# Key-masked attention layers: stacked operands built by one-hot matmuls instead of a DRAM round trip

**Profiler page.** How to read it: one execution, slowest core, us unless ns; L and a number is a source line. 1 busy time by engine, 2 the same in 40 slices (tenths; PEclk the granted TensorE clock), 3 DMA queues, 4 the chain that set the end, 5 groups by cost and what they waited for, 6 DMA issues and landing times. The chain is left out here.

```text
span 613.6 us, 10571 instructions; the slowest of 8 cores (603.8 to 613.6 us)
## 1 busy us (share of the span) xinstructions
PE 485.4 (79%) x3568; PEld 384.6 (63%) x3568; DVE 397.4 (65%) x1010; ACT 302.4 (49%) x685; POOL 233.4 (38%) x314
## 2 busy tenths in 40 slices
PE   2889999999887999999767799997346884654756
PEld 2678988898776899899657644443232533633535
DVE  4779968779956977767735778852826615552225
ACT  2455647666446666567624347773200671102553
POOL 3358646565405866646900322110600045200250
PEclk9988999999999999989986899998575797676787
DMA  8811051111110111510005250000234300257000
GB/s 236 300 52 36 2 174 66 28 64 66 53 52 0 53 53 53 151 32 1 1 1 158 89 135 29 3 4 0 36 126 151 109 3 19 93 183 210 21 9 10
DMA packets 21929, 43.93 MB, mean 72 GB/s; under 512 B 3346, under 2 KB 11131, under 8 KB 21364
## 3 DMA queue, kind: packets, MB, share of 16 engines
q1 hardware_dynamic: 21820, 43.23, 22.8%
q10 hardware_dynamic: 56, 0.02, 0.0%
HBM read 34.98 MB, written 5.35 MB: 66 GB/s over the span
## 5 line engine op out<-in xcount | busy, mean ns | idle before, releaser
L417 POOL TENSOR_TENSOR probs<-probs,denom 128x512 f32<-128x512 f32 x64 | 66.8, 1043 | 76.8 <-DVE denom L794 76.5
L410 POOL TENSOR_TENSOR w_lo<-lent,w_hi 128x512 fp32r<-128x512 f32 x32 | 41.5, 1298 | 38.7 <-ACT w_hi L346 22.1
L783 DVE CUSTOM_DVE_ANT_0 junk<-bank,zeros,lk_logit 128x512 bf16<-128x512 f32 x64 | 47.6, 746 | 8.3 <-PE bank L35 3.1
L1521 DVE CUSTOM_DVE_ANT_0 l1masked<-bank,l1mask 128x512 f32<-128x512 f32 x64 | 41.3, 688 | 11.3 <-PE bank L1351 6.7
L564 PE MATMUL bank<-ident,probs 128*128 128x128 f32 x256 | 40.1, 280 | 10.2 <-POOL probs L417 10.2
L800 DVE TENSOR_TENSOR pt_lo<-bank,pt_hi 128x512 fp32r<-128x512 f32 x64 | 43.6, 681 | 6.9 <-ACT pt_hi L678 6.8
L667 ACT ACTIVATE probs<-bank,neg_max 128x512 f32<-128x512 f32 x64 | 44.0, 688 | 7.3 <-DVE neg_max L783 7.3
L678 ACT ACTIVATE pt_hi<-bank 128x512 fp32r<-128x512 f32 x64 | 38.2, 596 | 16.9 <-PE bank L564 16.9
L1466 ACT ACTIVATE l1pt<-bank 128x512 f32<-128x512 f32 x64 | 34.7, 595 | 15.3 <-PE bank L1382 14.8
L564 PEld LDWEIGHTS bank<-ident,probs 128*128 128x128 f32 x256 | 30.4, 143 | 17.9 <-POOL probs L417 13.8
L33 PE MATMUL bank<-pt_hi,v_hi 128*128 128x256 f32 x128 | 39.2, 306 | 0.0
(11 more groups left out here) (400 smaller groups left out, 1564.6 us busy)
## 6 DMA issues: line engine op xcount, KB each, us to landing
lent<-in_kv_dram SPq DMA_DIRECT2D x16, 512.0 KB, 3.8
fcraw<-in_wq_dram SPq DMA_DIRECT2D x10, 256.0 KB, 6.6
l3k_stack<-l_k_rows SPq DMA_DIRECT2D x8, 294.0 KB
lent<-in_lk_dram SPq DMA_DIRECT2D x2, 1024.0 KB, 9.5
wo_raw<-in_wo_dram SPq DMA_DIRECT2D x1, 2048.0 KB, 21.3
wo_raw<-in_wo_dram SPq DMA_DIRECT2D x8, 256.0 KB, 3.9
fcraw<-in_fc_dram SPq DMA_DIRECT2D x2, 1024.0 KB, 8.0
fcraw<-in_l_w_dram SPq DMA_DIRECT2D x2, 1024.0 KB, 6.5
```

The costliest lines, as they stand in the source:

```text
L410: pool.tensor_tensor(w_lo[:, p % 2, at:at + 2], raw, w_hi[:, p % 2, at:at + 2].bitcast(FP32), ALU.subtract).then_inc(w_split, 1)
L417: pool.tensor_tensor(probs[:, g % RING, :], probs[:, g % RING, :], denom[:, at].broadcast_to([P, S]), ALU.mult)\
L783: dve.tensor_tensor_reduce(out=junk[:, g % 2, :], in0=s_bank(g), in1=zeros[:].broadcast_to([P, S]), scale=-SC0, scalar=lk_logit[:, qt, h:h ...
L1521: dve.tensor_tensor_reduce(out=masked[:, n % 2:n % 2 + 1, :], in0=s_bank(n).rearrange("p (c k) -> p c k", c=1), in1=mask[:, qt:qt + 1, :], ...
```

**Timings so far.**

| | before |
|---|---|
| time, median of 3 runs | 616.6 us (615.21 to 616.95) |
| profiled execution, its own time | 615.44 us |
| its span (slowest of 8 cores) | 613.6 us (cores 603.8 to 613.6) |
| TensorE busy in matmuls | 485.4 us (79%) |
| VectorE / ScalarE / GpSimd busy | 397.4 / 302.4 / 233.4 us |
| l2's first projection matmul | at 430.01 us |
| l3's first transposes | at 514.60 us |
| last MLP's first transposes | at 598.36 us |

**Task.**

```python
# third layer (the kernel's l2): x 256 queries, 512 keys
a = layer_norm(audio_kv)
Q, K, V = hidden @ Wq.T, a @ Wk.T, a @ Wv.T          # 16 heads x 16
scores = where(mask, Q K^T * 0.25, -inf)
out = softmax(scores) @ V
x = hidden + tanh(gate) * (out @ Wo.T)
# fourth layer (the kernel's l3): 128 own queries per core, 768 keys = 512 context rows and 256 rows of x
h = concat([ctx, x]); q = x @ q_w + q_b; k, v = h @ kv_w + kv_b
attn = softmax(where(mask, q k^T / 16, -inf)) @ v
out = rmsnorm(attn @ out_w + out_b + x); out = gelu(out @ w1) @ w2 + x
```

**Patch.**

- Selectors: four one-hot matrices per part (`copies`) and a mask column are built once, on GpSimd during the second layer. A matmul with one of them moves the rows of four heads to their places, all parts of one product accumulate in one PSUM bank, and the mask row is added there by one more matmul; ScalarE copies the bank to `k_stack` or `q_stack` and adds the rows of ones as a bias. The DRAM arrays, their stores and loads, and GpSimd's clearing of `q_alone` and `k_stack` are gone.
- Scores, and transposed scores, take only the 49 or 51 rows of one head (at row 0 or 64), two heads in two banks one after the other, instead of 128 rows with a zero half.
- The layer's preparation is one list of jobs, in which projections, one-hot matmuls and scores are interleaved; values are projected earlier, and the stacks of groups 2 and 3 are made between the scores of groups 0 and 1. l3 projects its second half of the keys and most of its values there, too.
- Before the slots, 10 matmuls whose results are not used are put in, and 2 more in l2's scores. The layer norm on l2's input is applied with two fused operations per tile instead of three single ones.

```diff
@@ -1309,6 +1309,10 @@
                     last.then_inc(back_used, 1)
                 if G >= 2:
                     next_weights.low(pool, (G,))
+                if G == 3:
+                    sel.clear(pool)
+                if 4 <= G < 8:
+                    sel.build(pool, sh.ident[:], G - 4)
...
+            sel.build_columns(dve, sh.ident[:])
...
-        self.KS = 512 // (2 * self.Q)
-        self.SU = 2 * self.KU // self.KS
-        self.NS = self.SU * self.U
+        self.SU = query_tiles
+        self.steps = self.SU * self.U
+        self.NS = 2 * self.steps
...
-        self.segs = [("ctx", 0, S)] + ([("x", S, own_keys)] if own_keys else [])
-        first, second = ([("k", kk, seg) for seg in self.segs] for kk in range(KD))
-        v = [("v", c) for c in range(self.KT // 2)]
-
-        self.chunks = [("x",), first[0], ("q",)] + first[1:] + second + v if own_keys else first + [("x",)] + second + [("q",)] + v
-        self.n_chunk = {x: n for n, x in enumerate(self.chunks)}
-        self.n_high = [sum(x[0] != "v" for x in self.chunks[:n + 1]) for n in range(len(self.chunks))]
+        ctx = lambda kk: ("k", kk, 0, S)
+        own = lambda kk: ("k", kk, S, own_keys)
+        keys = lambda G, *pieces: [("sk", G, x) for x in pieces]
+        score = lambda n: ("score", n // self.steps, n % self.steps)
+        if own_keys:
+            fill = [[ctx(1)], [own(1)], [("sq", 1), ("v", 0)], keys(2, 0, 1), keys(2, 2) + keys(3, 0), keys(3, 1, 2)]
+            self.jobs = [("x",), ctx(0), ("v", 1), own(0), ("q",), ("sq", 0)] + keys(0, 0, 1, 2) + keys(1, 0, 1, 2)
+            after = [("v", 2)]
+        else:
+            fill = [keys(2, 0), keys(2, 1), keys(3, 0), keys(3, 1), [("sq", 2)], [("sq", 3)], [], []]
+            self.jobs = [ctx(0), ctx(1)] + keys(0, 0, 1) + [("v", 0), ("v", 1), ("x",)] + keys(1, 0, 1) + [("q",), ("sq", 0), ("sq", 1)]
+            after = []
+        for n in range(2 * self.steps):
+            self.jobs.append(score(n))
...
+class Selectors:
+
+
+    def __init__(self, nc, ctx, semaphore):
+        sb = lambda n, s, d=FP32: ctx.enter_context(nc.sbuf_tensor("sel" + n, s, d))
+        self.copies = sb("copies", [P, 4, 4, P], FP32R)
+        self.mask_column = sb("mask_column", [1, P], FP32R)
+        self.ones_k, self.ones_q = sb("ones_k", [P, 1]), sb("ones_q", [P, 1])
+        self.blank, self.ready, self.columns = (semaphore(n, "sel") for n in ("blank", "ready", "columns"))
+
+    def clear(self, pool):
+        pool.memset(self.copies[:].bitcast(FP32), 0.0).then_inc(self.blank, 1)
+        pool.memset(self.mask_column[:].bitcast(FP32), 0.0).then_inc(self.blank, 1)
+
+    def build(self, pool, ident, kind):
+        if kind == 0:
+            pool.wait_ge(self.blank, 2)
+            pool.memset(self.mask_column[:, ROWS_S - 1:P:64].bitcast(FP32), 1.0).then_inc(self.ready, 1)
+        for r in ((0, 2), (1,), (0, 1), (2,))[kind]:
+            for h8 in range(2):
+                to = self.copies[:, kind, 2 * h8:2 * h8 + 2, :].rearrange("p v (half r d) -> p v half r d", half=2, r=4)[:, :, :, r, :]
+                of = ident.rearrange("p (d h8 half v) -> p h8 v half d", h8=2, half=2, v=2)[:, h8]
+                pool.tensor_copy(to, of).then_inc(self.ready, 1)
+
+    def build_columns(self, dve, ident):
+        halves = ident.rearrange("p (half r) -> p half r", half=2)
+        dve.tensor_reduce(self.ones_k[:], halves[:, :, ROWS_S:ROWS_K], AX.XY, ALU.add).then_inc(self.columns, 1)
+        dve.tensor_reduce(self.ones_q[:], halves[:, :, ROWS_S - 1:ROWS_S], AX.XY, ALU.add).then_inc(self.columns, 1)
...
-                sp.dma_start(k_rows[kk:kk + 1, 3 * HD * H8:, :], mask_bias[:].rearrange("b (o k) -> b o k", o=1).broadcast_to([1, H8, SK])).then_inc(mask_stored, 16)
-            def store_keys(kk, seg):
-                _, at, n = seg
-                sp.wait_ge(chunk_used, L.n_chunk["k", kk, seg] + 1)
-                for r in range(3):
-                    sp.dma_start(k_rows[kk, r * P:(r + 1) * P, at:at + n], k_part[r % 2][:, kk, at:at + n].bitcast(FP32)).then_inc(k_stored[kk], 16)
-
-            store_keys(0, L.segs[0])
-            sp.wait_ge(chunk_used, L.n_chunk["q",] + 1)
-            for kk in range(KD):
-                for r in range(3):
-                    sp.dma_start(q_rows[kk, r * P:(r + 1) * P, :], q_part[r // 2][:, kk, :].bitcast(FP32)).then_inc(q_stored[kk], 16)
-                for seg in L.segs[kk == 0:]:
-                    store_keys(kk, seg)
-                for G in (2 * kk, 2 * kk + 1):
-                    load_stacks(G)
-
-            sp.wait_ge(shift_loaded, 32)
-            next_weights.load(sp)
-            for G in range(1, NG):
+            for G in range(NG):
+                if G == 1:
+                    next_weights.load(sp)
                 sp.wait_ge(shift_high, G + 1)
                 load_shift(sp, G, 0)
                 sp.wait_ge(shift_ready, G + 1)
...
         def _(pool):
-            pool.memset(mask_bias[:], 0.0).then_inc(mask_ready, 1)
-            pool.memset(ones[:], 1.0).then_inc(mask_ready, 1)
-            pool.memset(neg_max[:], 0.0).then_inc(shifts_blank, 1)
-            for i in range(4):
-                pool.memset(q_alone[i][:].bitcast(FP32), 0.0).then_inc(setup_done, 1)
...
+                elif x[0] == "sk":
+                    G, piece = x[1:]
+                    kk, h8 = G // 2, G % 2
+                    width = 256 if piece == 2 else 512
+                    key = 512 if piece == 2 else 0
+                    pe.wait_ge(dve_done, L.n_dve["k", kk, key, SK - key if key else S])
+                    for pair in ((0, 1) if piece == 2 else (piece,)):
+                        to = bank[:, pair * 256:(pair + 1) * 256] if piece == 2 else bank
+                        for n in range(2):
+                            last = pe.matmul(to, sel.copies[:, n, 2 * h8 + pair, :], k_part[n][:, kk, key:key + width],
+                                             start=n == 0, stop=n == 1 and piece == 2)
+                        if piece < 2:
+                            pe.wait_ge(mask_ready, 1)
+                            last = pe.matmul(to, sel.mask_column[:], mask_row[:], start=False, stop=True)
+                else:
+                    pe.wait_ge(dve_done, L.n_dve["q",])
+                    for G in ((x[1],) if LQT > 1 else (2 * x[1], 2 * x[1] + 1)):
+                        for pair in range(2):
+                            at = (G % (1 if LQT > 1 else 2) * 2 + pair) * LQ
+                            for n in range(2):
+                                last = pe.matmul(bank[:, at:at + LQ], sel.copies[:, 2 + n, 2 * (G % 2) + pair, :], q_part[n][:, G // 2, :],
+                                                 start=n == 0, stop=n == 1)
+                last.then_inc(job_done, 1)
+
+            def scores(G, step):
...
+                for piece in range(2 if LQT == 1 and step == 2 else 1):
                     for half in range(2):
-                        pe.matmul(s_pair(n)[:, half, :], q_alone[G][:, half, pair, qt * P:(qt + 1) * P],
-                                  k_stack[G][:, pair, :], start=True, stop=True).then_inc(scores_done, 1)
+                        n = G * NS + 2 * step + half
+                        if LQT > 1:
+                            pair, qt = queries_of(step)
+                            out, keys = s_bank(n), slice(0, 512)
+                        else:
+                            pair, qt = (piece if step == 2 else step), 0
+                            out, keys = (s_bank(n)[:, piece * 256:(piece + 1) * 256], slice(512, SK)) if step == 2 else (s_bank(n), slice(0, 512))
+                        last = pe.matmul(out, q_stack[rows_of(half, ROWS_S), G, pair, qt * P:(qt + 1) * P], k_stack[G][rows_of(half, ROWS_S), pair, keys],
+                                         start=True, stop=True)
+                        if piece or LQT > 1 or step < 2:
+                            last.then_inc(scores_done, 1)
+
+            def scores_turned(G, step):
...
+                pairs = (step % 2,) if SU == 2 else (0, 1)
+                for pair in pairs:
+                    for k in range(KU):
+                        for half in range(2):
+                            at = slice((step // SU * KU + k) * P, (step // SU * KU + k + 1) * P)
+                            to = k * LQ if SU == 2 else (pair * KU + k) * LQ
+                            last = pe.matmul(t_bank(("st", G, 2 * step + half))[:, to:to + LQ], k_stack[G][rows_of(half, ROWS_K), pair, at],
+                                             q_stack[rows_of(half, ROWS_K), G, pair, :], start=True, stop=True)
+                            if pair == pairs[-1] and k == KU - 1:
+                                last.then_inc(st_done, 1)
...
+            pe.wait_ge(sel.ready, 13)
+            for x in L.jobs:
+                if x[0] == "score":
+                    scores(*x[1:])
+                    if LQT > 1 and x[1:] == (1, 0):
```

(195 more changed lines are left out.)

249 lines of the change are left out of this document (87 added, 162 removed).

**After the run.** Change in run time: -3.0%.

| | before | after |
|---|---|---|
| time, median | 616.78 us (615.21 to 618.55) | 599.82 us (595.7 to 604.71) |
| ratio to before, 95% interval | | 0.9702 (0.9637 to 0.9767) |
| profiled execution, its own time | 615.44 us | 598.4 us |
| its span, slowest core; all cores | 613.6; 603.8 to 613.6 us | 596.6; 579.2 to 596.6 us |
| TensorE busy, slowest core | 485.4 us | 509.9 us |

The change gains 17 us, half of the 34 that were forecast; 599.8 us lies above the range of 571 to 597. The cores, which were within 10 us of each other, are now 17 us apart. Ratios are always to runs of the kernel before on the same chip.

What follows compares the result with a forecast made beforehand. The prediction took latencies in the starts of the two key-masked layers, with TensorE idle, as the bound where the change acts. Its terms summed as 16 + 14 + 3 + 4 - 3 = 34 us, giving 583 us, range 571 to 597.

Steps and rivals of the forecast that it cites:

- From first scores to first transposed scores l2 saves 3 us and l3 stays: Score stages, 15.6 and 13.4 us before: l2 may save 3 us through less stack-load traffic, l3 stays as long.
- The first scores start 16 us earlier in l2 and 14 us in l3: Starts of both layers: with stack fills and DRAM trips gone, first scores come some 16 and 14 us earlier.
- Half-height matmuls save 2 us per layer in the slots: Slots of l2 and l3: overlapping half-height matmuls of two heads may save 2 us per layer.
- 2 us for building the selectors, 1 us for table loads and unused matmuls: Costs against the gain: about 2 us for selectors in the second layer, 1 us for table loads and unused matmuls.
- The strongest way to the other side: Rival: no overlap, waits at each bank, 25 one-hot steps in two layers eat 34 us; 620 us; slower 0.03.

**Why the prediction was right in direction and wrong in size.**

The forecast was a gain of 34 us, to 583 us; measured were 599.8 us, a ratio of 0.970 to the kernel before (0.964 to 0.977). The direction was right. **The main cause of the shortfall: the one-hot and projection matmuls that were moved between the scores, and the unused ones behind them, made TensorE the bound of the score stages of both layers (first scores to first transposed scores), and in l2 six of eight cores ran that stage at 1.2 GHz.** By the medians of the eight cores the two stages missed the forecast by 19 us and the starts of the two layers by 12 us; l3's slots gave 10 us more than forecast for a reason that the forecast did not know.

- *From first scores to first transposed scores l2 saves 3 us and l3 stays.* This is the step that failed. l2's stage went from 15.35 to 22.9 us (medians of eight cores), l3's from 12.5 to 21.2 us; 12.6 and 13.4 us had been forecast. The sum put the fill work between the scores at nothing: in l3 as if it hid under VectorE's maxima, and in l2 it was not named at all. On the slowest core TensorE was busy for 9.39 of 15.60 us of l2's stage before, and after the change for 21.58 of the stage's first 22.46 us, both at a granted clock of 0.50. So the low clock was there before, but did not set the length; with the new work it does. The fastest core ran the same stage at 1.00 in 13.7 us, close to the forecast. Making TensorE do more showed that the clock is a cause and not a companion: with ten unused matmuls put into two waits ahead of l2's scores, the kernel took 588.75 us, ratio 0.950 (0.946 to 0.954), and where the clock stayed up the stage took 13.6 us. So l2's miss is new work at the low clock; at the full clock the same work fits. In l3 the clock is a smaller part: with ten more unused matmuls ahead of its scores the stage ran at 1.00 and still took 19.6 us, 17.75 of them TensorE work, and without the unused matmuls ahead of the slots one core ran it at 1.00 in 17.1 us. By these figures an estimate for l3's 8.7 us is 4.6 us for the keys, values and stacks made between the scores, 2.5 us for the unused matmuls, and 1.6 us for the clock.
- *The first scores start 16 us earlier in l2 and 14 us in l3.* Direction right, size missed: 8.4 and 9.75 us (30.95 to 22.55, 27.55 to 17.8). The fills' stalls on VectorE did go (8.70 to 0.80 us, 9.38 to 1.53 us), and so did the trips through DRAM. But a wait of 2.38 us for a load appeared behind the first stall, and some of the values and one-hot matmuls that now stand ahead of the queries ran at a low clock: on the slowest core TensorE waited 3.11 us early in l2, and in the 9.0 us after it was busy throughout at a granted clock of 0.50. The one-hot matmuls were not priced too low: 0.63 us is the duration of one, and at the low clock matmuls of 512 columns started 0.43 us apart. The clock is not all of it: a core that kept 1.00 through this stretch, in the run with ten unused matmuls in l2's waits, needed 18.4 us, where the forecast comes to 15. What the rest is was not followed up.
- *Half-height matmuls save 2 us per layer in the slots.* The gain was 4 us in l2 and 11.6 us in l3 (35.2 to 23.6), and l3's has another reason, which I had missed although the trace showed it: the shift rows of the second group queued behind the last MLP's 2 MB of weights, and TensorE waited 5.71 us for them. The change issues these weights 7 us ahead of the slots. With the load put back to the first transposed scores, l3's slots took 34.4 to 35.9 us and the kernel 609.8 us; a wait of 4.34 us came back, and the clock stood at 0.50 for the 25.7 us after it. Of the 17 us gained, 7 (by the ratios) to 10 us (by the medians) hang on when one load is issued; with the load late l3 took 81.3 us in all, only 2 us less than before the change. For the forecast this gain was luck. What the half-height scores are worth alone was not tried.
- *2 us for building the selectors, 1 us for table loads and unused matmuls.* The selectors cost nothing that shows: l2 begins at 428.1 us, before at 428.9. The unused matmuls were undervalued: the ten ahead of the slots took 4.63 us at the low clock in l2 and 2.55 us in l3. Without them, and without the two in l2's scores, the kernel took 596.0 us, ratio 0.962 (0.9585 to 0.9654), little better, since l2's slots then ran longer at a lower clock (29.80 us at 0.80 against 26.39 us at 0.99 on one core).
- *The strongest way to the other side: half-height matmuls do not overlap, the job list waits at each bank, and every one-hot step costs over a microsecond at the low clock.* The low clock did come, a one-hot job of three matmuls and its score pair took 2.6 us at it (1.5 us at the full one), and the half-height pairs overlapped little. But the waits at the banks did not come: 0.9 us was the longest that TensorE waited for VectorE within l2's stage on the slowest core. So half of the gain was eaten, not all of it.

On the chip's rules: the Trainium skill, page "TensorE: Matmul & The Clock Gate", section "Part 1: The HAM clock gate", says that the low clock is the default, that sustained matmul activity releases it and idling brings it back. The traces agree in part with the second half: the clock fell around waits of 1.93, 3.11 and 4.34 us, but another core stood the same 1.93 us and kept it. They differ in the first: it stayed at 0.50 for 22.46 us in which TensorE was busy for 21.58, and for 25.7 us of l3's slots with 23.00 us busy; here the measurement decides. What distinguishes the work that holds the clock from the work that does not stays open; the runs only show that dense matmuls in the waits kept it up on some cores and not on others.

**What to carry to other kernels.**

Work that is moved into another engine's shadow has to be priced at the clock which that stage is granted, even where the low clock cost nothing before, and the slowest core, not the typical one, sets the time; read the clock by stage on every core before counting a stage as free. A wait of a few microseconds on TensorE may cost as much again by the low clock behind it (here a wait of 4.34 us, and slots longer by 10.9 us), so unused matmuls in waits ahead of a busy stage can pay (588.75 against 599.8 us) while those on the path did not. Before crediting a gain to the change's headline, look at what else moved: here the issue time of one 2 MB load carried 7 to 10 us of the 17.

**What the runs showed of the hardware that was not expected.**

- The low clock outlasts the wait by far: one stand of 4.34 us, then 25.7 us at 0.50 with TensorE 89% busy (23.00 of 25.70).
- Cores that run the same program come to differ by 14.6 us in one layer (66.2 to 80.8 us), most of it in a stage that took 13.7 us at a clock of 1.00 and 23.1 us at 0.50; before the change the spread in that layer was 2.5 us (82.1 to 84.6).
- VectorE's small instruction stood not for one of GpSimd's fills but for a close series of nine, 8.70 us, up to the end of the large fill of the values (439.68 us); with only the fills of the values left it took 0.80 us, again up to the end of that fill. The Trainium skill, page "SBUF — State Buffer", section "SBUF: two separate sides", tells of a port pair shared by the two engines, which one of them holds for a whole instruction while the other is blocked. The trace agrees that VectorE stops, and shows that a close series of fills does not let it in between; that it is this port pair, no run here shows.
- Half-height pairs overlap little: two score matmuls of 512 columns and 49 rows, followed by others of about that height, were 0.33 us ahead of the next at the full clock (461.78 to 462.11 us in the run with ten matmuls in l2's waits); two of 128 rows were 0.47 us ahead (481.90 to 482.37 us before the change).
- Ten unused matmuls that the second layer had before the change were worth 5 to 7.5 us there: in the run without them l2 began at 435.6 us instead of 428.1 to 430.6 us in the changed kernel and the other runs (medians), and the clock from 340 to 380 us was 0.66 to 0.74 on the eight cores instead of 0.93 to 1.00 in the changed kernel.
